# Attention scores in 64-row tiles of TensorE, one ring of three PSUM banks, and feed-forward steps placed between the row maxima

## The chip, the cores and the metric

The kernel runs on one core of a Trainium2 chip. The metric is the device time of one execution in microseconds (us). A core has five engines with an instruction stream each: TensorE (PE, its weight loads PEld), VectorE (DVE), ScalarE (ACT), GpSimd (POOL) and SyncE (SP, here only a DMA issuer). They meet by semaphores; each engine runs its own stream in order.

## The reference

```python
x = x + attn_a(layernorm(x))      # Mamba block, then a mixture of 8 experts, top 2
x = x + ffn(layernorm(x))         # p = 0
x = x + attn_b(layernorm(x))      # causal attention in a latent space
x = x + ffn(layernorm(x))         # p = 1
# attn_b, for 16 heads of size 8, T = 512:
attn = einsum('bhql,bkl->bhqk', q_lat, c_kv) / sqrt(hs)   # causal mask, softmax
y    = einsum('bhql,hld->bqhd', einsum('bhqk,bkl->bhql', softmax(attn), c_kv), v_eff)
# ffn, hidden 384:
h = silu(x @ wg.T) * (x @ wu.T);  return h @ wd.T
```

x is 4 batches x 512 tokens x 128, float32.

## The kernel before

The program has three stretches: the Mamba part (0 to about 326 us of the span), the mixture of experts in 46 blocks (to 509 us) into which small steps of the first feed-forward and the attention of batch 0 are put (`in_moe`), and the attention with what is left of both feed-forwards. The change is in the last one.

A head's scores are needed twice. **Maxima**: query-major scores (queries on partitions), 16 heads as 8 pairs j of two heads r; `turns` lists which query tile qt of which head goes where, five turns for a pair, and DVE takes the minimum of the negated, masked row from PSUM. POOL splits a half batch of maxima into three bf16 parts (`split_max`), PE transposes them (`place_max`), ACT copies them and a DMA places them as three extra rows of the queries. **Scores**: key-major; a unit c (64 in all, 16 for a batch) is four heads and one key tile kt. Its two steps ("scores", c, 0) and (c, 1) give two heads each in banks 0 to 3; the mask is added by a matmul of `identb` with `kmask`, ACT takes exp, and "values" multiplies with v in four tiles of 32 columns (float32, four passes) into bank 6, one unit later.

q and k are held as seven products of bf16 parts, 56 rows, plus 3 rows (of ones, of maxima). The queries of a pair stand in `qq` at partitions 0 and 64, and `kz` holds the keys of each head r in an array of its own whose other 64 partitions are zeros, so that one 128-row matmul gives one head. DMAs on SP's queue put these rows there (`place`); POOL clears `kz` (`clear_keys`, L789). `SL` = 3 sets of rows serve four batches.

The order is the list `steps`, made by hand-written rules: every engine goes through the same list and does its part of each step (`attend`). `PATTERN` gives for two units five "maxima", the scores and values, and one or two "short" places into which the list `later` is emptied. Six pairs of maxima stand ahead of the first scores (the **ramp**), with the feed-forwards p = 0 of batches 2 and 3 (`ramp`, "tile") and the inputs of batch 1 between them. Maxima use banks 4 and 5 in turn, all small products bank 7. The feed-forward p = 1 of all four batches stands after the last unit (`in_ffn` and the loop behind it).

```python
turns = (((0, 0, 0), (0, 2, P)), ((1, 0, 0), (1, 2, P)), ((0, 1, 0), (1, 1, 2 * P)), ((0, 3, 0),), ((1, 3, 0),))
PATTERN = (("maxima", 0, "use", "maxima", 1, "maxima", "values", "short"),
           (0, "use", "maxima", 1, "maxima", "values", "short"))
```

L1466 is the line of the helper `mm` that issues nearly every matmul, so PE's rows are told apart by their tiles and shapes. L1388 is a maximum, L999 an exp, L1019 a silu of the feed-forward, L1440 and L1420 products with it.

## Time and profile before

| | |
|---|---|
| median of 3 runs | 783.93 us (781.68 to 787.21) |
| the profiled execution | 778.63 us, its span 776.9 us |
| PE, DVE, ACT, POOL busy | 80%, 68%, 50%, 41% of the span |
| granted TensorE clock, mean | 0.921 |
| from the first maximum to the end | 266 us |

Times within the trace are counted from the span's start. A busy PE is one whose matmuls are in flight: the last part of each is its way through the array, so matmuls follow each other more closely than their durations say. The two levels of the granted clock are 1.2 and 2.4 GHz.

### The profile page before, as it was taken

Reading aid. Unit: us, or ns where it says so; the run is one execution under the profiler, and the core shown is the slowest. Engines: PE = TensorE matmul, PEld = TensorE weight load, DVE = VectorE, ACT = ScalarE, POOL = GpSimd, SP = SyncE. Lnnn points to the kernel's source line nnn. Section 1 sums busy time; section 2 is a strip of 40 time slices with the busy share of each in tenths; the row PEclk is TensorE's granted clock in tenths of the full one; section 3 lists DMA queues with packets and bytes.
Section 4 is the critical chain, followed back from the end, with each engine's and each line's share of the span. In section 5 each row is a group of like instructions: output and inputs, shape, how many; then the busy total and the mean of one; then the engine's idle time right before and its main releaser. Section 6 shows DMA issues by size and latency. Waiting matters only on the chain.

```text
span 776.9 us, 11250 instructions
## 1 busy us (share of the span) xinstructions
PE 618.8 (80%) x3556; PEld 368.0 (47%) x3575; DVE 524.5 (68%) x1346; ACT 387.6 (50%) x621; POOL 317.6 (41%) x288
## 2 busy tenths in 40 slices
PE   1956787787277777798789999956899697998897
PEld 1412333343022233498679988923454343444455
DVE  6689999966999999535223554376677486786052
ACT  1546666524355566165356656501266365465721
POOL 5229878600589888032647432444012012111010
PEclk9968999999589998899899999965999899899999
DMA  6600000001300000110131200531505205100001
GB/s 156 237 0 2 0 0 1 0 0 69 148 17 22 17 0 0 40 51 22 42 110 39 79 19 17 91 93 33 68 8 67 37 3 71 28 3 1 3 15 41
DMA packets 31676, 32.10 MB, mean 41 GB/s; under 512 B 5394, under 2 KB 26914, under 8 KB 31362
## 3 DMA queue, kind: packets, MB, share of 16 engines
q1 hardware_dynamic: 26274, 25.45, 14.2%
q0 software_dynamic: 2496, 5.15, 1.9%
q10 hardware_dynamic: 2848, 0.78, 0.5%
q8 instruction: 30, 0.49, 0.3%
q14 instruction: 28, 0.23, 0.1%
HBM read 13.90 MB, written 9.25 MB: 30 GB/s over the span
## 4 chain that ended last, share of the span: by engine, by line
PE 41%; DVE 8%; issue 4%; ACT 4%; DMA 2%; another core or an unknown queue 2%; POOL 1%; ACTq 1%; DVEq 0%; POOLq 0%
PE ps L1466 38%; DVE arena L1388 3%; DMA arena<-arena 2%; ACT arena L999 2%; PE ps L1752 1%; DVE arena L1254 1%; ACTq L991 1%; DVE stats L1082 1%; PE ps L1642 1%; DVE x L1328 1%; DVE arena L1264 1%; POOL arena L779 1%; POOL arena L769 1%; PE ps L1759 0%
## 5 line engine op out<-in xcount | busy, mean ns | idle before, releaser
L1466 PE MATMUL ps<-arena 128*128 128x128 f32 (+12 forms) x2427 | 383.7, 345 | 80.4 <-DVE arena L1388 15.2
L1466 PEld LDWEIGHTS ps<-arena 128*128 128x128 f32 (+4 forms) x2446 | 224.9, 153 | 205.1 <-issue 86.4
L1466 PE MATMUL ps<-arena,ident 128*128 128x512 f32 x256 | 131.2, 647 | 44.6 <-DVE arena L1264 44.6
L1254 DVE TENSOR_TENSOR_SCAN arena<-ps,arena 128x512 f32<-128x512 f32 x128 | 148.1, 1202 | 5.6 <-ACT ps L939 3.5
L1388 DVE CUSTOM_DVE_ANT_0 arena<-ps,cmask 128x128 f32<-128x128 f32 (+3 forms) x256 | 114.0, 505 | 35.7 <-PE ps L1466 29.3
L769 POOL TENSOR_TENSOR arena<-arena 128x1024 f32<-128x1024 f32 x64 | 127.0, 1999 | 12.6 <-DVE arena L1254 4.8
L939 ACT ACTIVATE ps<-arena 128x512 f32<-128x512 f32 x128 | 88.4, 693 | 68.7 <-DVE arena L1254 68.7
L999 ACT ACTIVATE arena<-ps 128x1024 f32<-128x1024 f32 (+3 forms) x128 | 85.0, 709 | 63.2 <-PE ps L1466 59.3
L1466 PEld LDWEIGHTS ps<-arena,ident 128*128 128x128 f32 x256 | 49.2, 203 | 106.7 <-DVE arena L1264 63.7
L1440 DVE TENSOR_TENSOR arena<-arena,ps 128x512 f32<-128x512 f32 x46 | 31.6, 688 | 85.4 <-PE ps L1466 39.8
L754 POOL DMA_INDIRECT moe_out<-arena,xT x46 | 45.6, 990 | 87.4 <-DVE arena L1412 77.2
L733 POOL TENSOR_TENSOR small<-small,neghalf 128x4 f32<-128x4 f32 (+1 forms) x18 | 22.2, 1235 | 112.0 <-DVE small L1344 65.2
L1046 ACT COPY arena<-arena 128x1024 f32 x46 | 48.2, 1047 | 25.5 <-issue 12.8
L1264 DVE TENSOR_TENSOR arena<-arena,ps 128x1024 f32<-128x1024 f32 x49 | 58.5, 1193 | 0.2
L1056 ACT ACTIVATE arena<-ps 128x512 f32<-128x512 f32 x52 | 31.1, 599 | 37.2 <-PE ps L1466 21.6
L1420 DVE TENSOR_TENSOR arena<-arena,ps 128x512 f32<-128x512 f32 x18 | 12.4, 687 | 44.7 <-ACT arena L1019 28.1
L806 POOL TENSOR_TENSOR x<-x,arena 128x128 f32<-128x128 f32 x16 | 7.3, 459 | 85.2 <-DVE arena L1401 85.2
L930 ACT COPY arena<-ps 128x512 f32<-128x512 f32 x64 | 37.2, 583 | 8.5 <-PE ps L1466 8.2
L779 POOL TENSOR_TENSOR arena<-arena 128x1024 f32<-128x1024 f32 x15 | 30.0, 1999 | 16.2 <-DVE arena L1254 16.0
L746 POOL DMA_INDIRECT moe_rows<-nb,xT x32 | 31.7, 990 | 11.1 <-issue 6.9
L1466 PE MATMUL ps<-kmask,identb 128*128 128x128 bf16 x256 | 35.7, 222 | 0.0
L1466 PEld LDWEIGHTS ps<-kmask,identb 128*128 128x128 bf16 x256 | 24.1, 100 | 13.5 <-issue 1.8
(181 smaller groups left out, 604.0 us busy)
## 6 DMA issues: line engine op xcount, KB each, us to landing
arena<-arena SPq DMA_DIRECT2D x120, 64.0 KB
moe_rows<-arena SPq DMA_DIRECT2D x2, 1495.0 KB, 11.9
arena<-moe_rows SPq DMA_DIRECT2D x8, 325.0 KB, 5.0
arena<-in_L_attn_a_Wg SPq DMA_DIRECT2D x1, 2048.0 KB, 9.7
arena<-in_L_attn_a_Wu SPq DMA_DIRECT2D x1, 2048.0 KB, 14.6
arena<-moe_out SPq DMA_DIRECT2D x4, 512.0 KB, 4.3
x<-n_L_attn_a_hidden_states SPq DMA_DIRECT2D x4, 256.0 KB, 4.7
out<-x SPq DMA_DIRECT2D x4, 256.0 KB, 2.3
```

The lines of the kernel that those rows point to most:

```text
L746: G.indirect_dma_start(moe_rows[h], bass.IndirectOffsetOnAxis(ap=slotu[:, h, k, t:t + 1], axis=0), nbr[:, t // TB, t % TB, :], None).then_ ...
L754: G.indirect_dma_start(moe_out[h], bass.IndirectOffsetOnAxis(ap=target[:, h, k:k + 1], axis=0), yb[:, i % YR, :], None).then_inc(s_yst[i % ...
L769: G.tensor_tensor(dBx[:, g % RING, :, :], dx[:, :, cs], bs[:, g % BS, :].unsqueeze(1).to_broadcast([P, CT, L]), ALU.mult).then_inc(s_dbx, 1)
L779: G.tensor_tensor(hC[:, k % SUMS, :, :], hst[:, p % STATES, :, :], cp[:, :].unsqueeze(1).to_broadcast([P, CT, L]), ALU.mult).then_inc(s_hp, 1)
L930: S.copy(bs[:, g % BS, :], bank(4 + g % 2)).then_inc(s_bs, 1)
L939: S.activation(bank(6 + e), delta[:, e, c * L:c * L + L], ACT.Exp, scale=aneg[:, e, n:n + 1]).then_inc(s_da, 1)
L999: S.activation(pt[:, c % 2, 2 * q:2 * q + 2, kt * P:L], ps[:, 2 * q:2 * q + 2, kt * P:L], ACT.Exp).then_inc(s_ex, 1)
L1046: S.copy(wst[:, i % 2, :, :].rearrange("p g f -> p (g f)"), wgu[:, bass.ds(expert, 1), :, :].rearrange("p o g f -> p (o g f)")).then_inc(s ...
L1254: V.tensor_tensor_scan(hst[:, g % STATES, e, :], bank(6 + e), dBx[:, g % RING, e, :], 0.0, ALU.mult, ALU.add).then_inc(s_scan, 1)
L1264: V.tensor_tensor(hC[:, k % SUMS, :, :], hst[:, g % STATES, :, :], bank(2 + g % 2).unsqueeze(1).to_broadcast([P, CT, L]), ALU.mult).then_i ...
L1388: last = V.tensor_tensor_reduce(out=junk[:, m % 2, col:col + w], in0=ps[:, 4 + m % 2, col:col + w], in1=cmask[:, L - w:L], scale=-1.0, sca ...
L1466: return T.matmul(o, l, rr, start=start, stop=stop)
```

## The change

- **Row tiles.** `kz` loses its zero half; a matmul of scores or maxima takes 56 or 59 partitions from 0 or from 64. In the built program these are 1036 matmuls in a tile of 64x128, 524 at row 0 and 512 at row 64, where the program before has 12. The mask becomes four matmuls of `eyes` with two halves of `kmask` (64 and 128 columns).
- **No clearing, four sets.** `clear_keys` (3 times), `zeror` and the zeros placed by DMA go; each batch has its own `qq` and `kz`.
- **Six turns** for a pair instead of five.
- **One ring.** Banks 4, 5 and 7 are handed out in turn (`bank_of`) to maxima and to every small product; PE waits for the reader of the use before (`free_bank`).
- **Order.** `SLOTS` gives three maxima to each unit. 12 slots of three maxima and one short place stand ahead of the first scores. Both feed-forwards of batches 2 and 3 (p = 0) and 0 to 2 (p = 1) become short steps "gate", "up", "f_down" between the maxima; only p = 1 of batch 3 stands after the last unit. Norm, turn and the first product of batch 1 move into the last blocks of the experts.
- **DMAs.** The placing of maxima moves from ACT's queue to SP's; the placing of q and k is spread over slots.

```diff
-        turns = (((0, 0, 0), (0, 2, P)), ((1, 0, 0), (1, 2, P)), ((0, 1, 0), (1, 1, 2 * P)), ((0, 3, 0),), ((1, 3, 0),))
+        turns = (((0, 0, 0), (0, 2, P)), ((1, 0, 0), (1, 2, P)), ((0, 1, 0),), ((1, 1, 0),), ((0, 3, 0),), ((1, 3, 0),))
...
+        SLOTS = ((0, "max", 1, "max", "short", "max", "values", "short"),
+                 ("max", "short", 0, "max", 1, "short", "max", "values"))
+        LEAD, OUTPUTS_FROM, LAST_INPUTS_FROM = 12, -10, 4
+        TURN_BANKS = (4, 5, 7)
...
+        def ffn(p, b):
+
+            return [("f_norm", p, b), None, ("f_normalise", p, b), ("f_turn", p, b), ("gate", p, b, 0), ("gate", p, b, 1),
+                    ("up", p, b, 0), ("gate", p, b, 2), ("up", p, b, 1), ("up", p, b, 2), ("f_down", p, b)]
...
+            for part in SLOTS[slot % 2] if slot >= 0 else ("max", "max", "max", "short"):
...
                 for r, qt, col in turns[n]:
                     w = (qt + 1) * P
-                    last = mm(ps[:, 4 + m % 2, col:col + w], qq[:, b % SL, j, qt * P:qt * P + P],
-                              kz[:, kslot(b), r, j, 0:w])
+                    rows = slice(64 * r, 64 * r + QR)
+                    last = mm(ps[:, k, col:col + w], qq[b][rows, j, qt * P:qt * P + P], kz[b][rows, j, 0:w])
...
                 for r in range(2):
-                    mm(ps[:, 2 * q + r, kt * P:L], kz[:, kslot(b), r, 2 * u + q, kt * P:kt * P + P],
-                       qq[:, b % SL, 2 * u + q, kt * P:L], stop=False)
+                    rows = slice(64 * r, 64 * r + MR)
+                    mm(ps[:, 2 * q + r, kt * P:L], kz[b][rows, 2 * u + q, kt * P:kt * P + P],
+                       qq[b][rows, 2 * u + q, kt * P:L], stop=False)
                 for r in range(2):
-                    last = mm(ps[:, 2 * q + r, kt * P:kt * P + P], identb[:], kmask[:], start=False)
...
+            def free_bank(what, *next_readers):
+
+                k = bank_of.get(what, 7)
+                for s, n in readers[k]:
+                    pe.wait_ge(s, n)
+                readers[k] = next_readers
+                return k
...
-                    S.preload_act_table(ACT.Exp)
...
-            pool.wait_ge(s_u2, NITEM)
-            clear_keys(1)
```

The order on PE in unit 24, where a key tile has all 512 queries: before, then the same unit and the start of the next now. wgT and wuT are the weights of gate and up, 32x512 x4 and 32x128 x4 are values.

```order
L1466 MATMUL ps<-arena 128x128
L1466 MATMUL ps<-arena 128x384
L1466 MATMUL ps<-arena 128x512 x2
L1466 MATMUL ps<-kmask,identb 128x128 x2
L1466 MATMUL ps<-arena 128x128
L1466 MATMUL ps<-arena 128x384
L1466 MATMUL ps<-arena 128x512 x2
L1466 MATMUL ps<-kmask,identb 128x128 x2
L1466 MATMUL ps<-arena 128x256 x2
L1466 MATMUL ps<-arena 32x128 x4
```

```order
L1443 MATMUL ps<-arena 128x512 x2
L1443 MATMUL ps<-kmask,arena 128x64 x2
L1443 MATMUL ps<-kmask,arena 128x128 x2
L1443 MATMUL ps<-arena 128x128
L1443 MATMUL ps<-arena 128x384
L1443 MATMUL ps<-xT,wgT 128x512
L1443 MATMUL ps<-arena 128x256
L1443 MATMUL ps<-arena 32x128 x4
L1443 MATMUL ps<-xT,wuT 128x512
L1443 MATMUL ps<-arena 128x256
L1443 MATMUL ps<-xT,wuT 128x512
```

Gate and up (full 128x128 tiles, float32) now stand among the row-tiled maxima. The tile size of consecutive matmuls changes 246 times in the program, 141 times before.

The order on ACT in units 8 to 10, where the feed-forward p = 0 of batch 3 now stands (L994 exp, L1017 silu); and units 8 to 11 before (L999 exp, L981 values' copy).

```order
L994 ACTIVATE arena<-ps 128x1024 x2
L1004 COPY arena<-ps 128x512
L1008 COPY arena<-ps 128x512
L1017 ACT_TABLE_LOAD
L1017 ACTIVATE arena<-ps 128x512
L994 ACT_TABLE_LOAD
L994 ACTIVATE arena<-ps 128x2x384 x2
L1017 ACT_TABLE_LOAD
L1017 ACTIVATE arena<-ps 128x512
L994 ACT_TABLE_LOAD
L994 ACTIVATE arena<-ps 128x2x256 x2
```

```order
L999 ACTIVATE arena<-ps 128x1024 x2
L1007 COPY arena<-ps 128x512
L981 COPY arena<-ps 128x64x8
L999 ACTIVATE arena<-ps 128x2x384 x2
L999 ACTIVATE arena<-ps 128x2x256 x2
L999 ACTIVATE arena<-ps 128x2x128 x2
```

exp and silu need different tables, so each switch has a load: 30 loads in the program, 10 before.

## Rows read from the trace of the kernel before

**Rows 1.** Busy time of the engines in the stretches of the attention.

```profile
core 0: us, PE busy (x) PEld busy (x) DVE busy (x) ACT busy (x) POOL busy (x), PEclk, DMA share, GB/s
510.00:545.00 35.00, 20.52 (x59) 9.37 (x61) 27.14 (x119) 4.12 (x7) 15.63 (x12) 0.56 0.27 58
565.00:713.00 148.00, 131.79 (x1130) 66.36 (x1142) 108.79 (x496) 82.65 (x132) 22.19 (x50) 0.95 0.19 28
713.00:736.00 23.00, 19.68 (x203) 9.38 (x202) 2.61 (x14) 17.97 (x29) 1.83 (x4) 1.00 0.01 2
736.00:777.00 41.00, 34.43 (x172) 21.75 (x164) 15.06 (x37) 9.62 (x15) 2.85 (x5) 1.00 0.09 27
```

**Rows 2.** Timeline (start, length): first maximum, exps of units 0 and 52, last values.

```profile
510.79 0.29 DVE L1388 CUSTOM_DVE_ANT_0 arena<-ps,cmask 128x128 f32<-128x128 f32 x1 [1.80 <-PE ps L1466]
565.07 2.64 ACT L999 ACTIVATE arena<-ps 128x1024 f32<-128x1024 f32 x3 [3.79 <-PE ps L1466]
713.10 1.94 ACT L999 ACTIVATE arena<-ps 128x1024 f32<-128x1024 f32 x2 [1.59 <-PE ps L1466]
735.82 0.16 PEld L1466 LDWEIGHTS ps<-arena 128*32 128x32 f32 x8 [0.50 <-ACT arena L999]
```

**Rows 3.** Who waited for whom in units 0 to 51: total, times, longest.

```profile
DVE arena L1388 <- PE ps L1466: 24.6, 26, 6.7
PE ps L1466 <- DMA arena<-arena: 9.1, 2, 5.8
```

**Rows 4.** Costliest groups: the maxima and the exps.

```profile
L1388 DVE CUSTOM_DVE_ANT_0 arena<-ps,cmask 128x128 f32<-128x128 f32 (+3 forms) x256 | 114.0, 505 | 35.7 <-PE ps L1466 29.3
L999 ACT ACTIVATE arena<-ps 128x1024 f32<-128x1024 f32 (+3 forms) x128 | 85.0, 709 | 63.2 <-PE ps L1466 59.3
```

**Rows 5.** Timeline of the ramp: a memset, a small DVE instruction beside it, one batch's combine.

```profile
512.20 3.54 POOL L789 MEMSET arena<- 128x4096 f32 x1
514.28 1.48 DVE L1344 TENSOR_SCALAR small<-mv 128x4 f32<-128x4 f32 x1
...
520.91 2.31 DVE L1328 SCALAR_TENSOR_TENSOR x<-arena,xT,x 128x128 f32<-128x128 f32 x8
```

**Rows 6.** PE in units 58 to 60: masks, values of 256 queries, scores of 512.

```profile
727.91 0.28 PE L1466 MATMUL ps<-kmask,identb 128*128 128x128 bf16 x2
728.12 0.64 PE L1466 MATMUL ps<-arena 128*32 128x256 f32 x8
728.92 0.38 PE L1466 MATMUL ps<-arena 128*128 128x512 bf16 x1 [0.16 <-ACT arena L999]
729.24 0.59 PE L1466 MATMUL ps<-arena 128*128 128x512 bf16 x2
```

**Rows 7.** PE after the last unit: gate, up, down.

```profile
737.88 1.02 PE L1466 MATMUL ps<-xT,wgT 128*128 128x512 f32 x2
738.74 1.02 PE L1466 MATMUL ps<-xT,wuT 128*128 128x512 f32 x2
770.46 2.94 PE L1466 MATMUL ps<-wdT,arena 128*128 128x128 f32 x24 [0.85 <-DVE arena L1420]
```

**Rows 8.** ACT in the expert part: two table loads between other work.

```profile
348.98 1.28 ACT L886 ACT_TABLE_LOAD   x1
350.27 0.26 ACT L886 ACTIVATE wtok<-wtok 128x64 f32<-128x64 f32 x1
350.55 1.28 ACT L1056 ACT_TABLE_LOAD   x1
351.84 0.60 ACT L1056 ACTIVATE arena<-ps 128x512 f32<-128x512 f32 x1
```

**Rows 9.** The end: layernorm of batch 3.

```profile
736.31 0.59 ACT L1007 COPY arena<-ps 128x512 f32<-128x512 f32 x1 [0.55 <-PE ps L1466]
747.54 0.87 DVE L1082 BATCH_NORM_STATS2 stats<-x 128x6 f32<-128x128 f32 x4 [0.57 <-POOL x L806]
750.24 1.12 DVE L1095 TENSOR_SCALAR nb<-x,mv,small 128x128 f32<-128x128 f32 x4 [0.58 <-POOL small L733]
```

More of the change, by code:

```diff
@@ L538, in build, with emit @@
-        steps.append(("values", NB * UNITS - 1))
-        steps += use
-        last = NB - 1
+        Q_PARTS, K_PARTS = (0, 0, 1, 0, 2, 1, 1), (0, 1, 0, 2, 0, 1, 2)
+        SLOTS = ((0, "max", 1, "max", "short", "max", "values", "short"),
+                 ("max", "short", 0, "max", 1, "short", "max", "values"))
+        LEAD, OUTPUTS_FROM, LAST_INPUTS_FROM = 12, -10, 4
+        TURN_BANKS = (4, 5, 7)
+        bank_of, later, placing, rest = {}, [], [], []
+        steps = []
+        def emit(*what):
+            name, args = what[0], what[1:]
+            steps.append(what)
+            if name in ("maxima", "place_max", "qk", "vals", "turn", "f_turn", "gate", "up", "f_down", "o_turn"):
+                bank_of[what] = TURN_BANKS[len(bank_of) % len(TURN_BANKS)]
+                while rest:
+                    steps.append(rest[0])
+                    b, w = rest.pop(0)[1:]
+                    placing.extend(("place", b, w, n) for n in range(7))
+            if name == "qk":
+                rest.append(("qk_rest",) + args)
+            elif name == "o_turn":
+                steps.append(("o_add",) + args)
+            elif name == "f_down":
+                steps.append(("f_add",) + args)
@@ new lines, in ffn, with inputs @@
+        def ffn(p, b):
+            return [("f_norm", p, b), None, ("f_normalise", p, b), ("f_turn", p, b), ("gate", p, b, 0), ("gate", p, b, 1),
+                    ("up", p, b, 0), ("gate", p, b, 2), ("up", p, b, 1), ("up", p, b, 2), ("f_down", p, b)]
+        def inputs(b):
+            return ffn(0, b) + [("norm", b), None, ("normalise", b), ("turn", b), ("qk", b, 0), ("qk", b, 1), ("vals", b)]
+        left = [("maxima", b, j, n) for b in range(NB) for j in range(PAIRS) for n in range(TURNS)]
@@ L542, in build @@
+        for short in later:
+            if short:
+                emit(*short)
+        assert not left and not placing and not rest
+        gates = [s[1:] for s in steps if s[0] == "gate"]
+        assert gates == [s[1:] for s in steps if s[0] == "up"]
         in_moe = {0: [("h2norm",)], 2: [("h2turn", 1)], 3: [("route",)], 4: [("top_a",)], 5: [("top_b",)],
@@ L559, in build @@
         NITEM = len(items)
[L561 to L567 removed]
+        X_FROM = 7
         def item(*what):
@@ L676, in _ @@
             for i in range(2 * NBLK):
-                attend(parts, in_moe.get(i, []))
+                attend(dict(qk_rest=place_all), in_moe.get(i, []))
             load_outputs(2)
             load_outputs(3)
-            attend(parts, steps)
+            for b in range(1, NB):
+                place_ones(b)
+            attend(dict(place=place, place_max=place_max), steps)
             for b in range(NB):
@@ L980, in vals @@
                 act.wait_ge(s_vpad, b + 1)
[L981 removed]
+                S.copy(vv[:, b, :, :, 0:HS], bank(bank_of.get(("vals", b), 7)).rearrange(
+                    "p (t h d) -> p t h d", t=TB, d=HS)).then_inc(s_vv, 1)
             def place_max(b, q):
@@ L1064, in _ @@
             attend(parts, steps)
-            attend(parts, before)
-            for b in range(NB):
-                for f in range(HT):
-                    tile_silu(tile_number(1, b, f))
-                    attend(parts, in_ffn.get((b, f), []))
         @block.vector
@@ L1450, in _ @@
             attend(parts, steps)
-            attend(parts, before)
-            for b in range(NB):
-                for f in range(HT):
-                    hid(1, b, f)
-                    if f == 1 and b:
-                        add(1, b - 1)
-                    attend(parts, in_ffn.get((b, f), []))
-            add(1, NB - 1)
         @block.tensor
@@ L1823, in _ @@
             attend(parts, steps)
-            attend(parts, before)
-            for b in range(NB):
-                for f in range(HT):
-                    ffn_tile(1, b, f)
-                    if f == 0 and b:
-                        ffn_down(1, b - 1)
-                    attend(parts, in_ffn.get((b, f), []))
-            ffn_down(1, NB - 1)
 _INS = ["hidden_states", "rms1_w", "rms2_w", "in_proj_w", "conv_w", "conv_b", "x_proj_w", "dt_proj_w",
```

377 lines of the change are left out of this document (166 added, 211 removed).

## The prediction

> **What bounds the kernel now.** I read the busy times by stretch first [rows 1], since the shares of the whole span mix three programs. The change touches what follows the first maximum at 510.8 us; four points on the timeline divide it [rows 2]: ramp 510.8 to 565.1 (54.3 us), units 0 to 51 to 713.1 (148.0), units 52 to 63, which have no maxima beside them, to 735.8 (22.7), and the end to 776.9 (41.1). In the ramp no engine is full, and TensorE is granted the lower of its two levels (mean 0.56 to 545 us, with PE busy in 20.5 of 35 us). In units 0 to 51 PE is busy in 131.8 of 148 us, DVE in 108.8, ACT in 82.7: PE bounds, and DVE's waits there are for PE [rows 3]. Twice PE waits for rows that a DMA places, 9.1 us [rows 3]. In units 52 to 63 ACT has 18 of 23 us and the chain scores, exp, scores of the next unit decides. At the end PE is busy in 34 of 41 us with the feed-forward p = 1.
>
> **How well a bill tells the time.** A 512-column matmul adds 0.21 us to the one before it (0.38 alone, 0.59 for two), 128 columns so 0.055 [rows 6]; values of 256 queries take 0.64, of which 0.21 are the way through the array, so 0.43 [rows 6]. Two mask matmuls start at 727.91 and are through after two times 0.055, at 728.02; values start at 728.12: a change of tile size costs 0.10 [rows 6]. A unit has 320 columns on average: scores 4 x 0.134 + 4 masks x 0.056 = 0.76, values 0.56, half a pair of maxima (1280 columns) 0.54, two changes 0.2; 2.06 x 52 = 107 us, and 14 us for inputs, output turns and placements: 121. Measured without the DMA waits: 148.0 - 9.1 = 139, so 1.15 times the bill. The sum over units of whichever engine has most in that unit gives 137: the same, by another way.
>
> **Expert part.** Turn (4 transposes, 0.43) and first product (0.86) of batch 1 move in where PE is the bound, with a normalise on DVE: +1.5 us.
>
> **Ramp.** It gets 12 slots of three maxima. DVE has 114.0 us for the maxima of 32 pairs [rows 4], 3.6 a pair: 21.6 for six. Beside them two combines at 2.3 [rows 5], one norm and normalise (0.87 + 0.38 + 0.17 + 1.12, [rows 9]), two rest parts at 0.69: 30 us, plus 1 for the sixth turn's waits. PE's part is 12 us at the high level; the lower level will be granted again, and where gates and products stand (five of 0.86 us, twice that then) PE is later than DVE, about 4 us in all. 35 us in place of 54.3: **-19.3**. Bounds 31 (PE hidden) and 42 (every handshake of PE exposed). POOL's clearing goes with it: beside a 3.54 us memset a DVE instruction that takes 0.17 elsewhere took 1.48 [rows 5, 9]. The five feed-forward tiles and downs that leave the ramp are paid in units 0 to 12.
>
> **Units 0 to 51.** The bill changes so. Scores go in pairs of row tiles: 2 x (0.134 + 0.029 + 0.056) = 0.44 in place of 0.76, -17 us. Maxima of one turn use one row tile, and DVE takes them one by one: nothing gained. The tile size changes 190 times in these units, counted in the order, for 101: +9. Ten gates, twelve ups at 0.86 (start of gate to start of up, [rows 7]) and four downs at 2.57 (24 at 0.107; 2.94 with the way through, [rows 7]): +29. New bill 121 - 17 + 9 + 29 = 142, times 1.15 = 163 us. But the bill is uneven now: units with a down have 4.9 to 6 us of PE work, others 1.5, and ACT leads in some. ACT has 52 x 1.33 us of exps [rows 4], 10 silus at 0.60 and, new, 17 table loads at 1.30 [rows 8]: 119 us in all; in unit 9 two silus and three loads make 6.7 us. DVE has 133 us. The sum of each unit's largest is 173. I take **168, +20**. The low bound is 151, the same sum over four units at a time, if queues and three banks level the load that far; the high bound 185, below. The DMA waits (9.1 us) are gone from this: batch 2's last rows are issued about unit 13, wanted in unit 20, batch 3's about 28, wanted in 36. If that cover fails they are back. Placing the maxima leaves ACT's queue, where two issues take 1.5 us; on SP's it stands behind at most one batch's rows and has four units, some 10 us, for a way of 5.
>
> New is PE's wait at a ring bank for the reader of three uses before, now often ACT's silu or DVE's product or add. Behind it stand the next scores, and ACT waits for those; I price it at nothing where the silu leads by more than a unit, and it is what the 1.15 and rival 2 stand for elsewhere.
>
> **Units 52 to 63** get a feed-forward (batch 2, p = 1): PE +7.7, ACT +1.8 and four loads, +5.2; the cheaper scores give 3.9 back on PE, but ACT bounds here: **+7** (5 to 9).
>
> **The end.** What follows the last values is one batch, in a chain: copy 0.5 to 1.1 after values start [rows 9], output turns, four divisions and POOL's adds to 5.3, statistics to normalised 3.8 (747.54 to 751.36, [rows 9]), turn and copy 1.5, gates and ups 5.4, last product with silu 0.8, down 2.94, add 0.7, output 2.8: 23.2 us for 41.1: **-17.9** (-20 to -15). The three other batches' 3 x 7.7 us of PE work are those paid above.
>
> **Sum.** +1.5 - 19.3 + 20 + 7 - 17.9 = -8.7 us: the profiled execution 778.6 becomes 769.9 (span 768.2). The median of before lies 5.3 above its profiled execution; I give the time on the median, 783.9 - 8.7 = **775.2**.
>
> **Rivals.** (1) *The load levels out.* For it: PE's waits are short now, and three banks let DVE run two turns behind. Against: ACT and PE are coupled through banks 0 to 3 with no slack, and f_add holds DVE until the down is through. Units 0 to 51 in 153: 760. (2) *The tables decide; slower.* Each silu stands between two exps, and the next unit's scores wait for the exp behind it. If PE's bill does not cover them, the 17 loads of units 0 to 51 add 22 us to 163: 185, and the last units 3 more than I gave: 775.2 + 17 + 3 = 795. It decides from the point where exp, load, silu, load (about 4 us) are longer than what PE has between two score steps; PE has 1.9 to 2.7 there, so ACT leads by 0.5 to 1.3 us each time by rows, which is within my 168; the full price needs PE to be late behind it as well, through the ring bank whose reader is the silu. For the load itself the rows show 1.28 us, with 0.02 before it and 0.01 to the next activation [rows 8]. The Trainium skill (ScalarE: Activation LUTs, What ACT_TABLE_LOAD costs) adds a drain of about 1.38 us to every switch; by that 20 more switches would cost 28 us more on ACT, and the kernel would end near 800. The rows of this case have no such drain. (3) *Row tiles do not run side by side.* Then scores cost 0.88 a unit for 0.76: 0.44 x 52 x 1.15 = 26 us more, and 5 in the last units: 806. Against: four column tiles of values do run side by side, or 256 float32 columns of four heads could not take 0.43 us [rows 6]. The Trainium skill (TensorEngine Tiling (Array Packing), Key Properties) says that a change of tiling mode drains TensorE; the trace agrees, at 0.10 us, and that is what I paid. (4) *The ramp* stays long because of the lower clock: +7, 782.
>
> **Chances.** My forecast, 767 to 783: 0.45. Rival 1: 0.2. Rival 2, with its half-way cases from 783 on: 0.2. Rival 3: 0.05. Rival 4: 0.1. To leave out no more than two tenths the range runs from 757 to 795: it takes in 1 and most of 2. A measurement of this kernel can tell about 1% (7.8 us) from no change. Below 776.1 lie rival 1 and a good half of my case, 0.50; above 791.8 most of rivals 2 and 3, 0.22; between, 0.28.
>
> **What would show it.** First maximum near 512, first exp of unit 0 near 547, of unit 52 near 715, last values near 745, end near 768. Scores of two heads start within a few hundredths of a us (against rival 3). No wait of PE for a DMA. ACT busy near 119 us in units 0 to 51. If exps of units 8 to 11 and 38 to 41 are more than 5 us apart with PE waiting for ACT, rival 2 is right; if units with a down are paid by short ones behind them, rival 1. The forecast is wrong in kind if PE or DVE waits long on a bank of the ring for a reader other than a maximum.

## The result, and the profile after

The changed kernel takes 794.08 us (median of 10, 789.72 to 798.14) beside 783.49 for the kernel before on the same chip: ratio **1.0126, 95% interval 1.0095 to 1.0158**, 1.3% slower, and clear of one. The forecast was 775.2: a gain of 8.7 us was forecast and a loss of 10.6 came, so the sign was wrong, although 794.08 lies just inside the stated range (757 to 795). The profiled execution took 794.70 us, with a span of 792.9.

The busy times of the changed kernel by stretch answer to [rows 1] (ramp, units 0 to 51, units 52 to 63, end):

```profile
519.00:557.60 38.60, 26.12 (x83) 8.76 (x84) 29.27 (x132) 4.78 (x7) 5.49 (x9) 0.52 0.31 76
557.60:737.20 179.60, 159.27 (x1490) 76.50 (x1492) 121.38 (x524) 109.75 (x160) 23.05 (x49) 0.92 0.14 24
...
737.20:767.20 30.00, 25.03 (x278) 11.56 (x274) 5.59 (x17) 24.77 (x36) 2.02 (x5) 1.00 0.10 28
767.20:792.90 25.70, 14.73 (x64) 8.62 (x64) 7.20 (x25) 4.24 (x6) 2.83 (x5) 0.80 0.04 11
```

The timeline, as [rows 2]: first maximum, exp of unit 0 with the silu (L1017) and the table load ahead of it, exp of unit 52, and the group of values that ends the last unit.

```profile
519.00 0.29 DVE L1378 CUSTOM_DVE_ANT_0 arena<-ps,cmask 128x128 f32<-128x128 f32 x1 [2.72 <-PE ps L1443]
555.73 0.60 ACT L1017 ACTIVATE arena<-ps 128x512 f32<-128x512 f32 x1 [2.70 <-PE ps L1443]
556.35 1.28 ACT L994 ACT_TABLE_LOAD   x1
557.64 1.02 ACT L994 ACTIVATE arena<-ps 128x1024 f32<-128x1024 f32 x1
737.22 1.02 ACT L994 ACTIVATE arena<-ps 128x1024 f32<-128x1024 f32 x1 [1.03 <-PE ps L1443]
766.53 1.11 PE L1443 MATMUL ps<-arena 128*32 128x256 f32 x16
```

Here is the time, beside the forecast:

| stretch | before | forecast | after | off by |
|---|---|---|---|---|
| to first maximum | 510.8 | 512.3 | 519.0 | +6.7 |
| ramp | 54.3 | 35 | 38.6 | +3.6 |
| units 0 to 51 | 148.0 | 168 | 179.6 | +11.6 |
| units 52 to 63 | 22.7 | 29.7 | 29.9 | +0.2 |
| end | 41.1 | 23.2 | 25.8 | +2.6 |

The column "off by" sums to 24.7 us, while the median was missed by 18.9: the profiled execution of the kernel before lies some 5 us below its median, that of the changed kernel at its median. Which stretch those 5 us belong to, one profile cannot tell.

The waits in units 0 to 51, as [rows 3]. The DMA's 9.1 us are gone. VectorE's maxima wait for PE (TensorE) longer than before (35.7 us for 24.6), and its f_add (L1414) waits too; ScalarE's exps wait less (44.6 us, for 53.2 in the kernel before).

```profile
ACT arena L994 <- PE ps L1443: 44.6, 41, 3.7
...
DVE arena L1378 <- PE ps L1443: 35.7, 39, 3.1
...
PEld ps L1443 <- DVE arena L1378: 20.8, 36, 1.8
...
DVE x L1414 <- PE ps L1443: 9.4, 4, 2.8
```

The groups of the maxima and the exps, as [rows 4]: as many and nearly as long each. What changed is the idle time ahead of them: 48.4 us for 35.7 at the maxima, 49.1 for 63.2 at the exps.

```profile
L1378 DVE CUSTOM_DVE_ANT_0 arena<-ps,cmask 128x128 f32<-128x128 f32 (+3 forms) x256 | 113.5, 487 | 48.4 <-PE ps L1443 47.5
...
L994 ACT ACTIVATE arena<-ps 128x1024 f32<-128x1024 f32 (+3 forms) x128 | 83.7, 702 | 49.1 <-PE ps L1443 48.8
```

**TensorE's time by level.** A second reading needs no list of instructions, only busy time and clock. I cut each stretch into slices of about 1 us and read busy time and granted clock in each: busy times clock is the work, counted at the high level; busy times (1 - clock) is what the low level adds; the rest is idle. From first maximum to end, in us:

| kernel | work | added by the low level | idle | sum |
|---|---|---|---|---|
| before | 209.7 | 13.3 | 43.0 | 266.1 |
| after | 195.7 | 29.5 | 48.8 | 273.9 |
| before, units 0 to 51 | 127.0 | 4.8 | 16.2 | 148.0 |
| after, units 0 to 51 | 146.3 | 13.1 | 20.4 | 179.6 |

By this reading the change did save TensorE work, 14 us of it, and the low level (+16) and idle time (+6) took more than that back. It is a reading of one profile each, and the split moves from profile to profile. Two kernels further down, with the late clearing and with f_add later, have the same steps in units 0 to 51: they show 9.9 and 10.6 us of low level there, where the changed kernel has 13.1, and 22.4 and 22.0 idle for 20.4, and take 179.0 and 179.4 us. So part of what the low level takes in one execution is idle time in another. Here is one fall of the clock, in units 2 to 7, in windows of 4 us:

```profile
567.00:571.00 4.00, 3.84 (x49) 2.11 (x47) 2.75 (x15) 0.75 (x3) 0.31 (x1) 1.00 0.02 4
571.00:575.00 4.00, 1.75 (x22) 0.95 (x23) 3.80 (x17) 2.48 (x3) 1.62 (x5) 0.99 0.00 0
575.00:579.00 4.00, 4.00 (x23) 2.22 (x21) 1.38 (x6) 2.73 (x4) 0.00 (x0) 0.50 0.03 10
579.00:583.00 4.00, 4.00 (x28) 1.03 (x27) 1.52 (x4) 1.00 (x3) 0.78 (x2) 0.66 0.00 0
583.00:587.00 4.00, 3.93 (x34) 2.02 (x34) 3.01 (x15) 2.18 (x6) 2.49 (x3) 1.00 0.16 41
```

VectorE works off queued maxima, a norm and a normalise (3.80 of 4 us), TensorE has 1.75 of 4, and then does the next batch's products at 1.2 GHz for some 6 us, full. In units 0 to 51 of the changed kernel I find five such falls, behind 573, 591, 639, 687 and 727 us; the kernel before has two there, and both follow its DMA waits. The one at 591 begins with a turn (L1740):

```profile
589.49 0.64 PE L1443 MATMUL ps<-arena 56*128 56x256 bf16 x9 [0.22 <-DVE arena L1378]
...
591.90 1.09 PE L1740 MATMUL ps<-ident,nb 128*128 128x128 f32 x4 [1.77 <-DVE nb L1083]
...
593.02 0.58 ACT L1008 COPY arena<-ps 128x512 f32<-128x512 f32 x1 [2.24 <-PE ps L1740]
...
593.75 2.05 PE L1443 MATMUL ps<-arena,wgT 128*128 128x512 f32 x2 [0.44 <-ACT arena L1008]
...
596.86 0.69 DVE L1378 CUSTOM_DVE_ANT_0 arena<-ps,cmask 128x512 f32<-128x512 f32 x1 [3.07 <-PE ps L1443]
```

The turn stands in TensorE's queue for a normalise, the gate for a copy, the next maximum 3.07 us for both. The gate takes 2.05 us, where [rows 7] has 1.02.

### The profile page after: what moved, and what is told of

Its sections match the earlier page's. It is cut to its first block and busy times, and to the rows that moved or that the text cites. A ratio compares the mean times of both kernels' runs of the same rounds, so it can differ in the third digit from the quotient of the medians.

```text
span 792.9 us, 11830 instructions
## 1 busy us (share of the span) xinstructions
PE 625.9 (79%) x3831; PEld 361.0 (46%) x3831; DVE 525.6 (66%) x1346; ACT 413.1 (52%) x641; POOL 307.1 (39%) x289
## 5 line engine op out<-in xcount | busy, mean ns | idle before, releaser
L1443 PE MATMUL ps<-arena 128*128 128x128 f32 (+16 forms) x2446 | 373.8, 353 | 71.4 <-DVE arena L1378 13.6
L1443 PEld LDWEIGHTS ps<-arena 128*128 128x128 f32 (+5 forms) x2446 | 220.0, 154 | 233.0 <-issue 114.3
L1378 DVE CUSTOM_DVE_ANT_0 arena<-ps,cmask 128x128 f32<-128x128 f32 (+3 forms) x256 | 113.5, 487 | 48.4 <-PE ps L1443 47.5
L994 ACT ACTIVATE arena<-ps 128x1024 f32<-128x1024 f32 (+3 forms) x128 | 83.7, 702 | 49.1 <-PE ps L1443 48.8
L1425 DVE TENSOR_TENSOR arena<-arena,ps 128x512 f32<-128x512 f32 x46 | 31.6, 687 | 86.4 <-PE ps L1443 50.8
L735 POOL TENSOR_TENSOR small<-small,neghalf 128x4 f32<-128x4 f32 (+1 forms) x18 | 22.3, 1238 | 106.5 <-DVE small L1332 59.2
L1039 ACT COPY arena<-arena 128x1024 f32 x46 | 48.1, 1046 | 23.4 <-issue 12.2
L1443 PE MATMUL ps<-kmask,arena 64*128 64x64 bf16 (+1 forms) x512 | 43.5, 208 | 0.0
L1443 PEld LDWEIGHTS ps<-kmask,arena 64*128 64x128 bf16 x512 | 33.4, 99 | 8.8 <-issue 1.5
L827 POOL CAST arena<-arena 128x32 bf16<-128x32 f32 x8 | 1.8, 220 | 81.3 <-DVE arena L1378 81.3
```

What stands on the lines that cost most here:

```text
L994: S.activation(pt[:, c % 2, 2 * q:2 * q + 2, kt * P:L], ps[:, 2 * q:2 * q + 2, kt * P:L], ACT.Exp).then_inc(s_ex, 1)
L1039: S.copy(wst[:, i % 2, :, :].rearrange("p g f -> p (g f)"), wgu[:, bass.ds(expert, 1), :, :].rearrange("p o g f -> p (o g f)")).then_inc(s ...
L1378: last = V.tensor_tensor_reduce(out=junk[:, m % 2, col:col + w], in0=ps[:, k, col:col + w], in1=cmask[:, L - w:L], scale=-1.0, scalar=3.0e ...
L1425: V.tensor_tensor(hs[:, i % 2, :], sg[:, m % 2, :], bank(2 + m % 2), ALU.mult).then_inc(s_hm, 1)
L1443: return T.matmul(o, l, rr, start=start, stop=stop)
```

## The experiments

Each kernel ran in five rounds against the kernel before. I compare the ratios to it; the changed kernel's is 1.0126.

**Table loads.** Silu replaced by a copy that needs no table; the silu is left out of the result.

```diff
-S.activation(fsg[:, n % 2, :], bank(bank_of["gate", p, b, f]), ACT.Silu, scale=DQ)
+S.activation(fsg[:, n % 2, :], bank(bank_of["gate", p, b, f]), ACT.Copy, scale=DQ)
```

> The changed kernel with the silu of the attention's 18 feed-forward tiles replaced by a scaled copy on ScalarE, which needs no table: the silu itself is left out of the result there, and with it some 20 table loads, 17 of them in units 0 to 51. If the tables decide (rival 2), units 0 to 51 fall from 179.6 to about 158 us and the last twelve units by 4 or 5, so the whole by 20 to 27 us (794 to about 770). If PE's work in the units and its coupling to the other engines decide and the loads lie beside it, the whole falls by 3 to 8 us only.

791.8 us, ratio 1.0143 (1.0114 to 1.0172): nothing gained. Units 0 to 51 take 176.4 us for 179.6:

```profile
557.10:733.50 176.40, 156.91 (x1490) 75.93 (x1491) 120.94 (x522) 89.27 (x143) 23.04 (x49) 0.93 0.14 24
```

ScalarE is rid of 20 us of work there, and the stretch is 3 us shorter. The loads lie beside TensorE's work. Rival 2 falls, although its 795 was the right number: that was luck.

**The clearing on POOL.** In the changed kernel it waits in the middle of block 39 for the down product of batch 1.

```diff
-                if i == 39:
-                    pool.wait_ge(s_fd, 2)
-                    clear_values(NB - 1)
...
             put_block(2 * NBLK - 1)
+            pool.wait_ge(s_fd, 2)
+            clear_values(NB - 1)
```

> The changed kernel with the clearing of batch 3's value buffer moved from block 39, where it waits for the down product of batch 1, to behind the last block, as the kernel before has it. If this wait, which holds POOL's queue for 7.6 us, is what makes batch 1's norm, turn and products and batch 0's k rows late, first maximum comes 4 to 6 us earlier (about 514 in place of 519.0) and the whole is 3 to 6 us shorter. If the lateness comes from elsewhere or the ramp gives it back (a 3.5 us clearing beside its first maxima), the whole moves by less than 1.5 us.

The changed kernel, POOL's timeline: it stands 7.64 us, three outputs go out one behind another, and the power for batch 1's norm (L735) comes last, at 508.17.

```profile
492.01 0.97 POOL L756 DMA_INDIRECT moe_out<-arena,xT  x1 [2.46 <-DVE arena L1402]
500.62 1.80 POOL L792 MEMSET arena<- 128x2048 f32 x1 [7.64 <-PE ps L1443]
...
508.17 1.05 POOL L735 TENSOR_TENSOR small<-small,neghalf 128x4 f32<-128x4 f32 x1
```

Its first scores of the maxima (PE) then wait for rows that a DMA places:

```profile
518.59 0.40 PE L1443 MATMUL ps<-arena 56*128 56x128 bf16 x4 [2.64 <-DMA arena<-arena]
```

With the late clearing the power stands at 502.62 and the clearing at 511.99, beside the first maxima (POOL, then the first maximum on DVE):

```profile
502.62 1.04 POOL L735 TENSOR_TENSOR small<-small,neghalf 128x4 f32<-128x4 f32 x1 [0.96 <-DVE small L1331]
...
511.99 1.82 POOL L792 MEMSET arena<- 128x2048 f32 x1
```

```profile
510.81 0.29 DVE L1377 CUSTOM_DVE_ANT_0 arena<-ps,cmask 128x128 f32<-128x128 f32 x1
```

Ratio 1.0100 (1.0070 to 1.0130). The first maximum varies by several us from run to run; over all profiles of this study it lies at 516.9 in the mean with the early clearing (10 profiles, 510.3 to 521.4) and at 511.7 with the late one (9, 509.1 to 515.8): 5.2 us. In the total the gain is 2 us here, not to be told from none, and 8 between the next two kernels (0.9935 and 0.983). The mechanism is shown; its size in the total is known only to some us.

**The feed-forwards p = 1 of batches 0 to 2 back at the end.** The diff shows the main lines.

```diff
-later = [None] + [("o_turn", o, qt) for qt in range(TB)] + later + ffn(1, o)
+later = [None] + [("o_turn", o, qt) for qt in range(TB)] + later + ffn(1, o)[:4]
...
+gu = lambda b: ffn(1, b)[4:-1]
...
+last += [turned_last[0]] + gu(1)[:3] + [turned_last[2]] + down(0) + [turned_last[3]] + gu(1)[3:]
+last += gu(2) + down(1) + gu(3) + down(2) + down(3)
```

Here turned_last is batch 3's f_norm, None, f_normalise and f_turn; batch 0's gates and ups stand ahead of them, between the four output turns.

> The changed kernel with gates, ups and downs of the feed-forward p = 1 of batches 0 to 2 taken out of the units and put behind the last values, mixed with the chain of batch 3; ring, row tiles and p = 0 stay as they are. End 25.7 to about 41 us, last twelve units 30 to about 20, units 0 to 51 lose 15.5 us of PE work. If work in the units costs its bill times 1.15 and more, with tables and waits for f_down and f_add, they fall by about 22 (179.6 to 158) and the whole by 12 to 18 us (about 780). If the units are filled to their real limit by something else (exps, maxima on DVE), they fall by 8 to 10 only and the whole stays within 4 us of 794.

775.6 us, ratio **0.9935** (0.9902 to 0.9969): 15 us less than the changed kernel. In the profiles units 24 to 47, which lose two feed-forwards, fall from 73.0 to 56.6 us (8.2 each), the last twelve from 29.9 to 21.3; the end grows from 25.8 to 38.4. Its end row:

```profile
741.30:779.70 38.40, 34.20 (x176) 22.06 (x172) 15.57 (x37) 9.66 (x16) 2.85 (x5) 1.00 0.10 28
```

Three feed-forwards cost 25.0 us in the units and 12.6 at the end, where TensorE is idle for 11 of 25.8 us of batch 3's chain, and another 3.4 are the low level's; filled, it runs at 1.00.

**Both.** The two edits together: ratio 0.9830 (0.9788 to 0.9872), and in a second run on another chip 0.9836 (0.9797 to 0.9875).

> The kernel with the feed-forwards p = 1 of batches 0 to 2 back at the end (which stood at 0.9935 of before) and also the clearing of batch 3's values behind the last block. If the clearing's 8 us at first maximum reach the end, 767 to 771 beside a kernel before of 781 (ratio 0.981 to 0.986). If the units give them back (by PE's clock at their start, or by chance), 773 to 776 (ratio 0.99 to 0.994).

> The kernel with feed-forwards p = 1 at the end and the late clearing once more, on the chip of the three spaced ones, as their standard: 0.983 of before within 0.005.

**And the feed-forwards p = 0 back in the ramp.**

```diff
-later += [("combine", 2), ("combine", 3)] + inputs(2)
+later += [("combine", 2), ("f_norm", 0, 2), ("combine", 3)] + ffn(0, 2)[2:] + ffn(0, 3) + inputs(2)[11:]
...
-later += inputs(3)
+later += inputs(3)[11:]
-for part in SLOTS[slot % 2] if slot >= 0 else ("max", "max", "max", "short"):
+for part in SLOTS[slot % 2] if slot >= 0 else ("max", "short", "max", "max", "short"):
```

> The same kernel and also the feed-forwards p = 0 of batches 2 and 3 back in the ramp (two small events in each slot of it, inputs of batch 2 behind them): no feed-forward beside exps except the last four products. What is left of the change is row tiles, the ring of three banks, place_max on the ring and batch 1's inputs ahead. If each feed-forward in the units costs some 8 us or more and in the ramp, where PE is busy in 26 of 38 us at the low clock, 4 to 6, units 0 to 11 fall from 51 to 33 to 37 us, the ramp rises from 37 to 45 to 50, and the whole is 758 to 766 (ratio 0.97 to 0.98). If the ramp pays in full for the low clock (15.4 us of PE work at the high one are 30), it is no better than the kernel with them in the units, 768 to 775.

Ratio 0.9895 (0.9855 to 0.9935). Ramp, and units 0 to 23, of this kernel, then of the one without this edit:

```profile
512.20:566.40 54.20, 36.15 (x126) 15.13 (x126) 34.91 (x151) 7.22 (x12) 9.06 (x13) 0.65 0.28 58
566.40:645.70 79.30, 69.28 (x659) 33.05 (x660) 55.51 (x242) 44.06 (x68) 14.70 (x27) 0.87 0.21 34
```

```profile
510.80:548.40 37.60, 24.93 (x83) 8.62 (x84) 29.42 (x133) 4.85 (x8) 8.31 (x12) 0.55 0.37 81
548.40:641.40 93.00, 81.79 (x700) 38.43 (x700) 60.63 (x259) 53.83 (x78) 15.62 (x28) 0.87 0.17 29
```

The ramp is as long again as in the kernel before (54.3), with a mean clock of 0.65; units 0 to 23 give back 13.7 us for 16.6. So this part of the change is worth a few us, and what is left in this kernel of it (row tiles, ring, place_max on the ring, batch 1's inputs early) 1.05%, 8 us. The expectation for the units failed: units 0 to 11, expected at 33 to 37 us, take 46.7 for 51.4, though only the last four products of a feed-forward are left in them (29.9 in the kernel before).

From the kernel before to the changed one there is so a chain of kernels, in us on 780: the rest of the change -8, p = 0 out of the ramp -5, p = 1 into the units +15, early clearing +8 (from 0.983 to 0.9935). That these give the +10 of the whole is no test of them, since the steps of a chain always sum to it; each is known to some 4 us, and holds for its place in the chain (the clearing was worth 2 in the other order).

This kernel has no feed-forward in units 12 to 51, and that is the plainest place to ask what the prediction's factor became. First the kernel before, then this one:

```profile
595.00:713.10 118.10, 102.49 (x881) 51.86 (x890) 83.97 (x383) 63.24 (x102) 16.34 (x39) 0.94 0.18 28
```

```profile
613.00:714.10 101.10, 88.88 (x1041) 43.29 (x1037) 79.95 (x373) 60.94 (x98) 12.11 (x34) 0.92 0.17 30
```

By level, TensorE's work there fell from 97.6 to 80.8 us, by 16.8. Without the 9.1 us of DMA waits the time fell from 109.0 to 101.1 only: the low level rose from 4.9 to 8.0, idle time from 6.5 to 12.2. The time is 1.25 times the work, where it was 1.12. VectorE is busy in 80 of the 101 us, as it was in 84 before: beside it the cheaper scores leave TensorE more to wait for. Whether that is what raised the factor, no run separates.

**Row tiles.** Both heads of a step, and both masks, on one row tile; the first head's rows are read twice, so the scores are not the reference's.

```diff
-rows = slice(64 * r, 64 * r + MR)
+rows = slice(0, MR)
...
-rows = slice(64 * r, 64 * r + 64)
+rows = slice(0, 64)
```

> The changed kernel with both heads of a scores step, and both mask products, on the upper row tile (it reads the first head's rows twice, so the scores are not the reference's): the same instructions, but one behind the other. By the bill this adds 0.44 us of PE a unit. If PE is the bound in the units, and row tiles do run side by side now, the whole is 20 to 28 us longer (814 to 822). If ACT or the coupling sets the pace, 5 to 12 us. If row tiles gave nothing (rival 3), 0.

831.2 us, ratio 1.0626 (1.0586 to 1.0666): 39 us more, beyond either expectation. Two scores of 384 queries, in the changed kernel (one pair, then one score of the next pair) and here:

```profile
628.04 0.34 PE L1443 MATMUL ps<-arena 59*128 59x384 bf16 x2
628.52 0.32 PE L1443 MATMUL ps<-arena 59*128 59x384 bf16 x1
```

```profile
641.15 0.49 PE L1443 MATMUL ps<-arena 59*128 59x384 bf16 x2
```

A pair takes the time of one. The 39 us are what the serial order costs with 64-row tiles; they are no gain over the kernel before, whose 128-row matmuls the prediction's bill puts at 0.76 us a unit, for 0.88 serial and 0.44 side by side. By level, this kernel has 217.3 us of work from first maximum to end, 52.0 added by the low level and 40.0 idle: 22 more of work, 22 more of low clock.

**The ring.** Maxima in banks 4 and 5, all small products in 7, as before.

```diff
-bank_of[what] = TURN_BANKS[len(bank_of) % len(TURN_BANKS)]
+bank_of[what] = (4, 5)[sum(s[0] == "maxima" for s in bank_of) % 2] if name == "maxima" else 7
```

> The changed kernel with the ring undone alone: maxima take banks 4 and 5 in turn, every small product bank 7, as the kernel before has it; order of events, row tiles and the rest as changed. If the shared ring is what costs the units (a maximum's matmuls behind the reader of a silu, a product or an add), this is 3 to 10 us faster than the changed kernel (784 to 791). If the third bank is a help (gates and ups back to back in one bank wait for their readers), it is 10 to 25 us slower (804 to 819).

823.5 us, ratio 1.0549 (1.0505 to 1.0593): 33 us slower. Units 0 to 51 +14.5, the next twelve +5.4, the end +14.4. In this order of steps the ring is a gain, and a large one where gates and ups follow each other (the kernel before, whose order was made for two banks and one, does without it); TensorE's weight loads wait 33.0 us for a maximum's reader, where they waited 20.8:

```profile
DVE arena L1378 <- PE ps L1443: 40.5, 44, 3.0
PEld ps L1443 <- DVE arena L1378: 33.0, 55, 1.4
```

**f_add later.** Each f_add one turn of maxima later.

```diff
+if name == "maxima":
+    while adds:
+        steps.append(adds.pop())
...
 elif name == "f_down":
-    steps.append(("f_add",) + args)
+    adds.append(("f_add",) + args)
```

> The changed kernel with each f_add of the units one turn of maxima later on VectorE, so that the engine does not stand still for the down product in front of a maximum whose scores are ready (15.6 us of such waits in six adds). If these waits are part of the cost of a feed-forward in the units, the whole is 3 to 8 us shorter. If PE, which works on the down product all that time, is what the units wait for, it moves by less than 2 us.

Ratio 1.0177 (1.0139 to 1.0214): no gain. That fits TensorE being at work, while VectorE stands there, on what it waits for.

**Useless work against the clock.** The maxima's matmuls of batches 0 and 1 twice, in the changed kernel and in the one with both edits:

```diff
+                    if b < 2:
+                        mm(ps[:, k, col:col + w], qq[b][rows, j, qt * P:qt * P + P], kz[b][rows, j, 0:w])
                     last = mm(ps[:, k, col:col + w], qq[b][rows, j, qt * P:qt * P + P], kz[b][rows, j, 0:w])
```

> The changed kernel with each matmul of the maxima of batches 0 and 1 issued twice into the same bank (the second overwrites the first with the same numbers): useless work, 0.54 us a pair at TensorE's high level, 8.6 us in all, of which 3.2 in the ramp, 3.2 in units 0 to 11 and 2.2 behind. It only makes TensorE busier where maxima stand alone. If the low clock after such light stretches is what the feed-forwards in the units pay (mean 0.52 in the ramp, 0.86 in units 0 to 11), the clock rises and the time does not grow, or falls by up to 5 us. If the clock is only a companion, the ramp stays the same or grows by 1 to 2 us, the units grow by the added work, and the whole by 4 to 9 us.

> The kernel with feed-forwards p = 1 at the end and the late clearing (ratio 0.983), and also each matmul of the maxima of batches 0 and 1 twice, as in the doubled changed kernel. If the clock decides, 0.976 to 0.983; if it is only a companion, 4 to 9 us longer, 0.988 to 0.994.

Ratios 1.0268 (1.0223 to 1.0312) and 0.9985 (0.9948 to 1.0023): 11 and 12 us slower, so in the total the added work (10.8 us in the first one's profile) costs its price. In the first the clock did not rise (0.51 in the ramp, 0.84 in units 0 to 11, which take 56.2 us for 51.4). In the second it did in units 0 to 11, to 0.93 from 0.86: they hold 44.3 us of work for 39.4 and take the same 51.4 us, with 3.3 us of low level for 6.8. So within these units the length follows the low level; why the second kernel is 12 us slower all the same (its profile is 7.4 longer, 3.8 of them ahead of the first maximum, 2.9 in the ramp) is open.

**Spread products.** Empty places behind gates and the second up of batch 3 (the diff); in a second kernel behind its turn and every product, with batch 2's feed-forward in a ramp of two events a slot.

```diff
-later += inputs(3)
+later += [s for e in inputs(3)[:11] for s in ((e, None) if e and e[0] == "gate" or e == ("up", 0, 3, 1) else (e,))]
+later += inputs(3)[11:]
```

> The kernel with feed-forwards p = 1 at the end and the late clearing (ratio 0.983), and also the feed-forward p = 0 of batch 3 spread over units 7 to 15, about one product a unit, in place of 7 to 13. If heavy units followed by light ones (PE waits, then DVE waits, and the clock falls between) are what a feed-forward in the units costs beyond its bill, units 0 to 23 fall from 93.0 to 86 to 89 us (ratio 0.975 to 0.979). If only the sum of the work counts, they stay within 1.5 us of 93.

> The same, with batch 3's products spread over units 7 to 14, and two small events in each ramp slot, so that the feed-forward p = 0 of batch 2 lies in the ramp (where the kernel with both of them there had 54.2 us, and 37.5 without). If half of that load costs half, the ramp is 45 us and units 0 to 23 fall from 93 by 8 to 12: about even with the kernel it is made from (0.98 to 0.985). If the ramp's cost is the second feed-forward's (the first fits beside the maxima, which hold DVE for 30 us), the ramp is 40 to 42 and the ratio 0.972 to 0.977.

0.9954 (0.9919 to 0.9988) and 0.9950 (0.9920 to 0.9979): both over 1% slower than the kernel they are made from. In the first one's profile units 0 to 23 take 91.8 us for 93.0, units 24 to 35 3.5 more; in the second's the ramp takes 56.1, and units 0 to 23 74.4 (the one feed-forward costs the ramp as much as two did). Behind the first maximum the profile of the first is 1.3 us longer; another 5.0 lie ahead of it, where nothing was changed. The rest of its 10 us is open.

**Spaced turns.** An empty place ahead of each turn and behind it, and rows placed two at a time so that they still come in time (not in the diff); a third kernel has one more ahead of place_max.

```diff
-("f_normalise", p, b), ("f_turn", p, b), ("gate", p, b, 0)
+("f_normalise", p, b), None, ("f_turn", p, b), None, ("gate", p, b, 0)
-("normalise", b), ("turn", b), ("qk", b, 0)
+("normalise", b), None, ("turn", b), None, ("qk", b, 0)
```

> The changed kernel with one empty place in the queue of small events between a normalise and its turn and between a turn and its first product (placement of rows two at a time, so that the later products are still placed in time). In the changed kernel TensorE stands at these turns 7.3 us for VectorE's normalise, behind which stand queued maxima, then for ScalarE's copy, and the next scores and maxima stand behind the turn; the clock falls after two of these stands (575 and 595 us). If these stands in TensorE's queue are what a feed-forward costs beyond its bill, the whole is 6 to 12 us shorter (ratio 0.998 to 1.006). If they are filled by other waits, it stays within 3 us (1.009 to 1.017).

> The same spacing in the kernel with feed-forwards p = 1 at the end and the late clearing (ratio 0.983). By the first theory 3 to 8 us shorter (0.973 to 0.979), by the second the same.

> The last kernel with one more empty place ahead of each placing of the maxima, where TensorE stands 6.5 us in all for POOL's split. If stands in its queue cost their length, 2 to 5 us shorter than the last one; else the same.

Changed kernel: 1.0134 (1.0090 to 1.0177), no gain. Units 0 to 51 take 179.0 us in place of 179.6: the first twelve are 9 shorter, units 24 to 35 9 longer, since the products have moved there. Behind the first maximum its profile has 21.0 us of low level for 29.5, but 52.6 idle for 48.8 and 2.3 more work, and is 2.3 us shorter: 8.5 us less at the low level bought next to nothing. With both edits 0.9804 (0.9758 to 0.9850), and 0.9830 with the extra place: not to be told from 0.9836. Where a stand at the turn goes, another wait takes its place.

**A filled light stretch, and a stand put in.** The first issues the maxima of batch 1's first two pairs four times; the second repeats two exps.

```diff
+                    for _ in range(3 if b == 1 and j < 2 else 0):
+                        mm(ps[:, k, col:col + w], qq[b][rows, j, qt * P:qt * P + P], kz[b][rows, j, 0:w])
```

```diff
+                if c in (28, 44) and q == 1:
+                    for _ in range(4):
+                        ch.link(S.activation(pt[:, c % 2, 2 * q:2 * q + 2, kt * P:L], ps[:, 2 * q:2 * q + 2, kt * P:L], ACT.Exp))
```

> The changed kernel with each matmul of the maxima of batch 1's first two pairs, which run in units 4 to 7, issued four times in place of once: 3.2 us of useless work at the high level, put into the light stretch behind which the clock falls at 575 us. If the fall goes and the clock is what the units pay, units 0 to 11 show a mean clock above 0.92 and take no longer than 51.4 us for all the added work. If the clock falls anyway, or the heavy part was not bound by TensorE, they grow by 3 to 6 us.

> The changed kernel with the second exp of units 28 and 44 run five times over in place of once, each waiting for the one before (same numbers again): ScalarE holds the chain for some 4 to 5 us at each of two places where TensorE is at its high level and stays there in the changed kernel (651 to 684, 695 to 724 us). If a stand costs only itself, the whole grows by 5 to 9 us (queued maxima hide a part). If TensorE's clock falls behind each stand and its work there is at half speed for some us, the rows show the low level behind both and the whole grows by 11 to 16 us, more than ScalarE was given.

The filled kernel, in windows of 4 us over the same units (it starts 8.7 us earlier than the changed one): the light stretch at 561 has 3.07 of 4 us busy, and the clock stays.

```profile
557.00:561.00 4.00, 4.00 (x46) 3.04 (x45) 2.39 (x12) 0.45 (x2) 0.00 (x0) 1.00 0.01 2
561.00:565.00 4.00, 3.07 (x39) 1.67 (x38) 3.73 (x20) 2.63 (x4) 1.11 (x2) 1.00 0.00 2
565.00:569.00 4.00, 3.75 (x40) 2.05 (x38) 2.11 (x13) 2.46 (x4) 0.82 (x4) 1.00 0.03 7
569.00:573.00 4.00, 4.00 (x33) 1.51 (x33) 1.87 (x5) 1.89 (x3) 0.49 (x1) 1.00 0.01 3
```

By level, units 0 to 11 have 45.1 us of work, 1.7 of low clock, 5.3 idle; the changed kernel has 39.5, 6.7, 5.3. **5.6 us of useless work took 0.7 us** (3.2 were expected to be added). In the whole nothing is gained: 1.0148 (1.0103 to 1.0193).

The stand put in, on ScalarE, and TensorE's windows around it:

```profile
665.41 4.18 ACT L996 ACTIVATE arena<-ps 128x1024 f32<-128x1024 f32 x4
669.63 1.02 ACT L997 ACTIVATE arena<-ps 128x1024 f32<-128x1024 f32 x1
```

```profile
664.00:668.00 4.00, 2.20 (x37) 1.19 (x29) 3.20 (x16) 3.45 (x4) 0.92 (x4) 1.00 0.01 2
668.00:672.00 4.00, 1.02 (x7) 0.38 (x7) 0.00 (x0) 3.94 (x6) 0.00 (x0) 0.84 0.00 0
672.00:676.00 4.00, 4.00 (x30) 1.47 (x33) 1.64 (x9) 2.14 (x4) 0.00 (x0) 0.50 0.15 44
676.00:680.00 4.00, 3.98 (x56) 1.76 (x48) 3.33 (x17) 1.60 (x4) 0.00 (x0) 0.81 0.56 88
```

805.2 us, ratio 1.0324 (1.0291 to 1.0356). ScalarE was given 2 x 4.2 = 8.4 us; units 24 to 47 grew by 13.9 (73.0 to 87.0), the whole by 1.98%, 15 us. By level in these units: idle +8.3, low clock +6.7, work -1.0. The low level stands right behind both, from 670.7 to 677.5 us and from 725.3 to 735.5. So a stand of TensorE costs itself and then nearly as much again: here it is shown that the low clock makes the time longer.

**The best version** by its median is the one with both edits and spaced turns, 767.68 us beside 783.47, ratio 0.9804; the others with both edits are not to be told from it. Its ramp and units 0 to 51:

```profile
509.10:541.90 32.80, 20.38 (x74) 7.38 (x74) 28.36 (x128) 3.63 (x6) 8.31 (x12) 0.54 0.44 98
541.90:703.50 161.60, 142.05 (x1433) 67.76 (x1429) 116.20 (x520) 99.32 (x150) 23.11 (x49) 0.92 0.16 25
```

## Why the prediction was wrong

**Expert part, +1.5: wrong by 6.7.** The step counted a turn and a product of batch 1 and left out the one instruction with a wait that moved. The prediction booked the clearing's leaving the ramp as a gain and never asked where it went: into POOL's queue ahead of batch 0's key rows, of batch 1's norm and of the blocks' outputs. 5.2 us of it are shown; the rest lies within the spread of the profiles.

**Ramp, 35: near.** 38.6, within the bounds; TensorE is busy 26.1 us at 0.52. That was the stated reason for +4, and it came out larger.

**Units 0 to 51, 168: the step that failed, by 11.6.** TensorE's work was sized well: forecast from 121 to 142, +21; measured 127.0 to 146.3, +19.3. The factor was not. I took 1.15 from units whose clock fell only behind two DMA waits, and carried it over to units with other work in them. There the low level added 13.1 us in place of 4.8, and idle time without the DMA waits (16.2 - 9.1 = 7.1) became 20.4: the time is 1.23 times the work, where it was 1.09.

Unevenness may be a part of that: the prediction named it and then levelled it out: the sum of each unit's largest engine had said 173, and I took 168. It is not the whole. The kernel with p = 1 at the end and p = 0 in the ramp has one gate, two ups and a down left in units 0 to 51, 5.2 us. The prediction's own terms give it (121 - 17 + 9 + 5.2) x 1.15 = 136 us, and it takes 147.7: 12 us too many with hardly a feed-forward there, where the same terms (163) miss the changed kernel by 16. In its units without any the factor is 1.25. So the factor had grown already where the row tiles made TensorE's bill smaller beside the same maxima and exps; a factor on one engine's bill leaves out what the others need. That the low level makes a stretch longer is shown by the stand put in, and in units 0 to 11 by the filled and the doubled kernel; how much of the 11.6 us it holds is not shown. It took 9.9 and 10.6 us in two kernels with the same steps and the same length, and 8.5 us less of it in the spaced kernel bought 2.3.

**Units 52 to 63 and the end.** 29.7 was right. The end was 25.8 for 23.2: TensorE is idle for 11.0 us of its chain, and the gates behind run at the low level (3.4 us of it).

**What the whole plan was worth.** By the prediction's own terms the p = 1 feed-forwards cost 17.7 us in units 0 to 51 and 7 behind, and brought 17.9 at the end: already a loss of some 7 us, hidden in a sum whose gain was the ramp's. Measured: 25.0 for 12.6 in the profiles, 15 us in the total. The p = 0 feed-forwards stood there with the ramp's 19.3 us for the same 17.7, a small gain, and measured 5. Summed apart, the two moves would have called for the kernel with the first alone.

**The rivals.** 1, the load levels out: no; nor did spreading or spacing make it do so. 2, the tables: the time was right, the mechanism wrong; the exps of unit 8 and 9 are indeed 9.5 us apart, but taking the loads out changes nothing (1.0143). ScalarE was busy in 109.8 us of units 0 to 51, for the 119 forecast. The drain that the Trainium skill (ScalarE: Activation LUTs, What ACT_TABLE_LOAD costs) adds to each switch does not appear: the silu ahead of unit 0's exp ends at 556.33, the load begins at 556.35 and takes 1.28, and the exp begins at 557.64. 3, row tiles one behind the other: no; side by side, and 39 us are lost when they do not. 4, the ramp by the low clock: half of it. That waits on the ring for a reader other than a maximum would mean an error in kind did not come up: in units 0 to 51 the weight loads wait 3.5 us for a silu and 3.0 for a product with it, and without the ring this kernel is 33 us slower.

## What to carry to other kernels

Sum each move of a change by itself, at the place it leaves and at the place it goes to: work that a long dependent chain could hide is cheap there and dear in a stretch that TensorE fills. Price a stand of TensorE above its length, since the work behind it runs at the low level for a while; a factor taken from one stretch does not hold for an uneven one, nor for one in which that engine's bill has shrunk beside the others'. And follow each wait that a diff moves on a quiet queue, above all on POOL's, to everything queued behind it.

## What the runs showed of the hardware

- Two scores matmuls of 384 columns on two row tiles take 0.34 us, one 0.32, two on the same row tile 0.49.
- The clock fell behind light stretches in the middle of dense work, five times in 180 us (0.50 from 575 us on, behind 4 us of which TensorE was busy in 1.75). With 4.2 us of ScalarE work put in its way, TensorE's next 4 us were granted 0.50 although it was busy in all of them.
- Serialised scores brought 22 us of work and also 22 us more at the low level, though TensorE had less idle time than in the changed kernel (40.0 for 48.8): six of its falls in units 0 to 51 last 6.8 to 10.2 us, where the changed kernel's five last 3.4 to 6.8. Why, no run here tells.
